# Two pieces of TensorE's order moved forward in a fused cross-attention, feed-forward and expert kernel

**Profile.** How to read it: one execution, slowest core, us unless ns; L and a number is a source line. 1 busy time by engine, 2 the same in 40 slices (tenths; PEclk the granted TensorE clock), 3 DMA queues, 4 the chain that set the end, 5 groups by cost and what they waited for, 6 DMA issues and landing times.

```text
span 939.5 us, 24082 instructions
## 1 busy us (share of the span) xinstructions
PE 810.2 (86%) x6244; PEld 690.9 (74%) x6244; DVE 620.8 (66%) x2437; ACT 547.3 (58%) x2177; POOL 423.4 (45%) x848
## 2 busy tenths in 40 slices
PE   5599999999999999999999999998753399999930
PEld 4488888887888888788878888776642289999930
DVE  1734767777777777777777777767764445555535
ACT  4267766676676767666766667665521156666610
POOL 2012235556545565445665455654453144444420
PEclk9599999999999999999999999989975599999975
DMA  7110000000000000000000000000250122222236
GB/s 237 55 50 8 11 12 14 14 17 20 15 17 13 15 18 19 17 14 14 18 16 12 14 10 11 14 13 14 73 171 9 48 57 62 63 62 63 62 107 185
DMA packets 44416, 39.11 MB, mean 42 GB/s; under 512 B 10705, under 2 KB 38219, under 8 KB 44235
## 3 DMA queue, kind: packets, MB, share of 16 engines
q1 hardware_dynamic: 34296, 23.91, 8.8%
q0 software_dynamic: 4352, 8.95, 2.9%
q10 hardware_dynamic: 5664, 5.02, 1.8%
HBM read 25.74 MB, written 12.12 MB: 40 GB/s over the span
## 4 chain that ended last, share of the span: by engine, by line
PE 74%; DVE 12%; issue 5%; DMA 4%; POOL 2%; ACT 2%; SPq 1%; DVEq 1%; POOLq 0%; ACTq 0%
PE bank L656 11%; PE bank L657 9%; PE bank L658 9%; PE bank L806 8%; PE bank L694 8%; PE bank L816 7%; PE bank L667 6%; PE bank L780 5%; PE bank L675 5%; DMA pads<-ye_d 2%; DVE z L1131 1%; DVE raw_x L1041 1%; PE bank L685 1%; DMA g_init<-L_xattn_g_init 1%; PE bank L716 1%
## 5 line engine op out<-in xcount | busy, mean ns | idle before, releaser
L881 ACT ACTIVATE probs<-bank,neg_top 128x78 f32<-128x78 f32 x512 | 157.9, 321 | 5.5 <-DVE neg_top L1068 4.9
L497 POOL TENSOR_SCALAR var_x<-mv_x 128x1 f32<-128x1 f32 x96 | 32.7, 341 | 267.9 <-DVE mv_x L1046 267.0
L867 ACT ACTIVATE probsT<-bank 78x512 f32<-78x512 f32 x128 | 76.0, 594 | 125.4 <-PE bank L675 125.3
L573 POOL DMA_INDIRECT ye_d<-ye,row_out x72 | 70.3, 976 | 96.9 <-DVE row_out L1288 92.3
L881 ACT ACTIVATION_READ_ACCUMULATOR probs<-bank,neg_top 128x1 f32 x512 | 103.4, 202 | 0.0
L1068 DVE TENSOR_REDUCE neg_top<-bank 128x4 f32<-128x312 f32 x128 | 59.7, 466 | 58.1 <-PE bank L667 57.6
L667 PE MATMUL bank<-G,hT 128*128 128x312 f32 x256 | 93.1, 446 | 0.5 <-ACT G L910 0.5
L694 PE MATMUL bank<-probsT,V 78*64 78x128 f32 x1024 | 85.7, 289 | 1.5 <-ACT V L895 1.1
L806 PE MATMUL bank<-xtT,w_now 128*128 128x128 f32 x576 | 82.9, 288 | 3.7 <-issue 1.9
L656 PE MATMUL bank<-ctxT_hi,A_lo 128*128 128x308 f32 x256 | 83.0, 324 | 0.8 <-DVE ctxT_lo L1135 0.8
L951 ACT ACTIVATE hbT<-bank,w_now 128x128 f32<-128x128 f32 x288 | 81.7, 373 | 0.5 <-PE bank L806 0.5
(11 more groups left out here) (226 smaller groups left out, 2208.9 us busy)
## 6 DMA issues: line engine op xcount, KB each, us to landing
xt<-xe_d SPq DMA_DIRECT2D x72, 64.5 KB, 1.8
pads<-ye_d ACTq DMA_DIRECT2D x8, 512.0 KB, 4.6
rows<-ctx SPq DMA_DIRECT2D x32, 77.0 KB
patch<-ctx SPq DMA_DIRECT2D x32, 77.0 KB
G<-L_ffn_W SPq DMA_DIRECT2D x1, 2048.0 KB, 8.4
out<-x_res SPq DMA_DIRECT2D x8, 256.0 KB, 4.0
ye_d<-ye,row_out POOLq DMA_INDIRECT x72
G<-L_xattn_Wkv SPq DMA_DIRECT2D x1, 1024.0 KB, 6.5
```

Source lines behind the costliest of these rows:

```text
L867: act.activation(probsT[:, t % 2, :, :].rearrange("p h s -> p (h s)"), PT[0:JN, :], ACT.Copy)\
L881: ins = act.activation(probs[:, s % 3, i, :], SC[s % 2][:, JN * i:JN * i + JN], ACT.Exp, bias=neg_top[:, s % 2, i:i + 1], accum_out=den[:, ...
```

**Timings so far.**

| what | value |
|---|---|
| median of 3 runs | 940.17 us |
| the profiled execution's own time, its span | 941.33 us, 939.5 us |
| TensorE matmul busy (PE) | 810.2 us (86%) |
| VectorE busy (DVE) | 620.8 us (66%) |
| ScalarE busy (ACT) | 547.3 us (58%) |
| GpSimd busy (POOL) | 423.4 us (45%) |
| PE busy from 270 to 490 us | 214.88 of 220 us, granted clock 1.00 |
| share of the chain that ended last | PE 74%, DVE 12%, issue 5%, DMA 4%, POOL 2% |

**Reference program.**

```python
x = x + tanh(g_xattn[0]) * _L0_xattn_ref(_layernorm(x), ctx_2048, Wq, Wkv, null_kv, Wout, ln_scale, ln_bias)
x = x + tanh(g_ffn[0])   * _L0_ffn_ref(_layernorm(x), w1, conv_w, conv_b, w2)
x = x + tanh(g_xattn[1]) * _L1_xattn_ref(_layernorm(x), ctx_2048, mask_BxS2_if0, W_in, b_in, g_res, g_init)
x = x + tanh(g_ffn[1])   * _L1_ffn_ref(_layernorm(x), Wg, W1, b1, W2, b2)
```

**Modification.** In slot 2 the transposition of `h3` (b-3) comes ahead of the nine matmuls of the convolution (b-2) where it came behind them. In slot 3 the eight matmuls of the output projection (b-1) come ahead of the six of the folded keys where they came behind them. The waits move with their instructions; the other engines' lists, the arithmetic and the buffers are unchanged.

```diff
@@ -724,6 +724,14 @@
                         pe.matmul(T1[0:J, 0:D], scanT[:, :], hp[:, :], start=True, stop=True).then_inc(m["dep_done"], 1)
+                if q == 3 and valid(b - 1):
+                    need(pe, m["oT_ready"], 4 * b)
+                    need(pe, m["hT_ready"], upto(b + 2, B))
+                    need(pe, m["y_taken"], b - 1)
+                    for i in range(INNER // 128):
+                        mm = pe.matmul(YH[:, 0:D], attnT[:, (k + 1) % 2, i, :], w_out[:, i, :],
+                                       start=(i == 0), stop=(i == INNER // 128 - 1))
+                    mm.then_inc(m["y_done"], 1)
                 if valid(g + 1, NG):
...
@@ -761,6 +769,10 @@
                         pe.transpose(YH[:, 0:S], h1[:, :], ident[:, :]).then_inc(m["hT_done"], 1)
+                    if valid(b - 3):
+                        need(pe, m["h3_ready"], b - 2)
+                        need(pe, m["gate_taken"], b - 3)
+                        pe.transpose(T2[:, 0:S], h3[:, :], ident[:, :]).then_inc(m["T3_done"], 1)
                     if valid(b - 2):
...
                         mm.then_inc(m["conv_done"], 1)
-                    if valid(b - 3):
-                        need(pe, m["h3_ready"], b - 2)
-                        need(pe, m["gate_taken"], b - 3)
-                        pe.transpose(T2[:, 0:S], h3[:, :], ident[:, :]).then_inc(m["T3_done"], 1)
-                if q == 3 and valid(b - 1):
-                    need(pe, m["oT_ready"], 4 * b)
-                    need(pe, m["hT_ready"], upto(b + 2, B))
-                    need(pe, m["y_taken"], b - 1)
-                    for i in range(INNER // 128):
-                        mm = pe.matmul(YH[:, 0:D], attnT[:, (k + 1) % 2, i, :], w_out[:, i, :],
-                                       start=(i == 0), stop=(i == INNER // 128 - 1))
-                    mm.then_inc(m["y_done"], 1)
```

**Outcome.** Slower: a run takes 2.2% more time than it did.

With the change the kernel takes 962.63 us (median of 4 runs, 960.91 to 963.62) against 940.39 us for the kernel before beside it (median of 4 runs): a ratio of 1.0225, 95% interval 1.0191 to 1.0258. It is slower by 22.2 us. The direction was forecast; the time is 0.6 us above the upper end of the range.

The account below looks back on a forecast made before the run. The prediction took TensorE to bound the pipeline over the items. The new stop, 28 x 0.65 = 18 us lowered to 17 us, plus 0 us for the projection, gave 957 us, range 950 to 962 us.

Parts of the forecast that it names:

- TensorE bounds the pipeline, so a stop adds almost in full: Pipeline over the items: TensorE is busy 214.88 of 220 us (270 to 490 us), so any further stop adds almost fully.
- The stop is about 0.65 us, the end of the index search less the transposition's turn: At the moved h3 transposition: TensorE stands 415.71 - 415.12 = 0.59 us plus 0.06 us for the signal, about 0.65 us an item.
- Both signals matter, h3 and the search behind it: The moved transposition needs h3, written from 415.21 us, and the index search behind it, ended at 415.71 us.
- The chain over GpSimd shifts with TensorE and recurs: The VectorE and GpSimd chain starts from TensorE's earlier work in the same item, so the 0.65 us stop recurs.
- The moved projection counts 0 us: Output projection ahead of the folded keys: ends about 0.9 us earlier, but VectorE is busy and nothing starts sooner: 0 us.
- The wait for the quantised input stays: TensorE's regular wait, about 0.46 us an item (10.5 us in 23), hangs on slot 1's second linear layer and stays.
- 28 transpositions, and a smaller stop in the first and last items: Over the pipeline: 28 x 0.65 = 18 us, taken as 17 us because GpSimd has less to do in first and last items.

**Why the prediction was right in its mechanism and 5 us short in its size.**

The kernel got slower by 22.2 us (940.39 to 962.63 us, ratio 1.0225, 1.0191 to 1.0258), because TensorE now stands once an item at the transposition of the third normalisation, with the ready convolution behind it. With that transposition moved alone the kernel took 960.04 us; with both moves and the transposition put just three matmuls later it took 941.59 us; with both moves and GpSimd's 1.1 us scatter taken out from ahead of the roots that h3 needs it took 940.3 us (938.1 us with the scatter moved and neither of the two moves).

- **TensorE bounds the pipeline, so a stop adds almost in full: right.** An item got longer by 0.67 us on average over 23 steady items, with a mean stop of 0.58 us (0.64 us in the usual item). TensorE was busy for 214.88 of 220 us before and 210.22 after (270 to 490 us).
- **The stop is about 0.65 us, the end of the index search less the transposition's turn: right for the usual item.** The transposition of the first normalisation (h1), just ahead in TensorE's list, and that of the third (h3) start 0.75 us apart with the stop and 0.11 us apart without: 0.64 us. The hand-over from VectorE took 0.12 us (444.28 to 444.40 us) where 0.06 us was taken.
- **Both signals matter, h3 and the search behind it: right.** With the search run ahead of h3, while VectorE waits anyway, the kernel took 952.6 us: the stop got shorter, and what stayed of it hangs on h3.
- **The chain over GpSimd shifts with TensorE and recurs: right.** The stop came back in every steady item, and it went when the chain began 1.1 us sooner.
- **The moved projection counts 0 us: right.** Moved alone it gave 940.16 us against 939.72 us, ratio 0.999 (0.9958 to 1.0023). VectorE reads the projection 1.6 us after it is done.
- **The wait for the quantised input stays: right.** It was 10.5 us in 23 before and 10.8 us in 24 after.
- **28 transpositions, and a smaller stop in the first and last items: the steps that failed.** The count of 28 ended with its rows at 660 us. The pipeline goes on to about 724 us, and the trace before has 32 such transpositions (count, min/median/max ns, first and last start):

```profile
L774 PE MATMUL bank<-ident,h x32: 270/272/448, 119.3 to 723.7; 128*128 128x128 f32 x32
```

The first two had no stop indeed, and the very last waits 4.07 us in both kernels, so 29 can carry the new stop: 29 x 0.65 = 19 us, where the forecast had 17 us. The last six of the 29 came out 7.1 us longer, 1.2 us each, instead of less than 0.65 us each. Three of the six had long waits:

```profile
628.96 0.30 PE L775 MATMUL bank<-ident,h 128*128 128x128 f32 x1 [1.74 <-DVE best_at L1151]
...
710.20 0.44 PE L775 MATMUL bank<-ident,h 128*128 128x128 f32 x1 [1.28 <-DVE best_at L1151]
...
730.13 0.45 PE L775 MATMUL bank<-ident,h 128*128 128x128 f32 x1 [2.30 <-DVE best_at L1151]
```

The other three stood for 0, 0 and 0.48 us. In the last items not only GpSimd but TensorE too has less to do (no folded keys for a next group, and at the very end no scores), so the turn of the transposition can come sooner. That reading comes from the program and is not shown by a run. Nor need all of the 7.1 us be the stop: TensorE's granted clock, 1.00 before that, was 0.83 on average in these six items before and 0.81 after, and with the projection moved alone, where no transposition waited, the six took 116.5 us at 0.79, against 112.6 us before. So the stop there is worth anything from 3 to 7 us, which stays open. The profiled executions of the two kernels are 19.7 us apart: 15.5 us from the 23 steady items and 7.1 us from the last six, less 0.3 us of lead at the start and 2.6 us behind the pipeline. The medians are 22.2 us apart. What is shown is the 15.5 us; how the rest of the 22.2 us divides is not.

**What to carry to other kernels.**

On an engine that runs its list in order, moving an instruction forward costs what its inputs are late by at its new turn, paid by everything ready behind it. Compare the turn with the end of the last input, per item: here 0.6 us early cost 22 us, and 0.7 us later cost nothing. An earlier result gains only if its reader is idle then. Count the occurrences over the whole program and not in a window: here 28 were 32. And look at the fill and the drain apart: here the same instruction waited 0 us in the first two items, some 0.5 us in the usual one and up to 2.3 us near the end, where the granted clock differs from run to run as well.

**What the runs showed of the hardware.**

A small GpSimd instruction takes longer beside one of VectorE. In some items of the kernel with both moves the two transpositions are 0.38 us apart and not 0.75 us. The timelines of GpSimd and VectorE in such an item (first pair) and in a usual one (second pair):

```profile
421.59 0.19 POOL L539 TENSOR_TENSOR ratio<-ratio 128x1 f32<-128x1 f32 x1
421.66 0.48 DVE L1078 TENSOR_TENSOR probs<-probs,rden 128x312 f32<-128x312 f32 x1
...
441.88 0.48 DVE L1078 TENSOR_TENSOR probs<-probs,rden 128x312 f32<-128x312 f32 x1
441.90 0.51 POOL L539 TENSOR_TENSOR ratio<-ratio 128x1 f32<-128x1 f32 x1
```

The same GpSimd instruction on one column takes 0.19 us when it starts 0.07 us ahead of VectorE's two-input multiplication, and 0.51 us when it starts 0.02 us behind it. It then ends 0.05 us after the multiplication's end (442.41 and 442.36 us). In the steady 23 items of the kernel with both moves it started ahead in 4, some 0.03 us behind in 15 and 0.25 us behind in 3 (0.28 to 0.29 us, and again it ended 0.05 us after the multiplication); the trace of the kernel before shows the same three cases. The 0.32 us go straight into the root, h3 and the stop: the four such items took 20.2 us each, and those with 0.51 us took 20.6 to 20.8 us. The Trainium skill's page "SBUF — State Buffer" (section "Who interferes with whom") says that a VectorE instruction with two SBUF inputs contends with a GpSimd instruction that reads SBUF, and that the order of issue decides who waits. The trace agrees, with 0.19 against 0.51 us; that the port is the cause was not tested by a run.
